# Stores split by half, later LoRA rows of layer 1, and its identity added on VectorE, in a four-layer residual kernel

**Profile.** One profiled execution on the slowest core, in us unless ns is written; L12 is line 12 of the kernel. 1 busy time (PEld: TensorE's weight loads), 2 busy tenths in 40 slices (PEclk: granted clock), 3 DMA queues, 4 the chain that ended last, 5 costly groups with the idle time before them and its releaser, 6 DMA issues.

```text
span 119.9 us, 1384 instructions; the slowest of 8 cores (112.0 to 119.9 us)
## 1 busy us (share of the span) xinstructions
PE 95.1 (79%) x538; PEld 70.0 (58%) x538; DVE 44.8 (37%) x71; ACT 35.3 (29%) x49; POOL 44.5 (37%) x51
## 2 busy tenths in 40 slices
PE   4697999899739919999999999999999999800000
PEld 4554888688427809999999999733333346400000
DVE  5252858466991077998790211011011111000000
ACT  4124555447640099695501110100101010200000
POOL 2014998899898463173303030335370000000000
PEclk9999999999975695999999999999999999997555
DMA  2989999989989999969999998369999981111110
GB/s 56 217 269 298 359 303 323 256 239 239 265 260 254 232 404 320 285 120 328 322 342 306 342 336 260 148 150 339 344 295 288 368 338 53 52 51 51 50 49 29
DMA packets 6656, 28.60 MB, mean 239 GB/s; under 512 B 866, under 2 KB 1242, under 8 KB 4730
## 3 DMA queue, kind: packets, MB, share of 16 engines
q0 software_dynamic: 2928, 17.89, 47.2%
q1 hardware_dynamic: 3722, 10.63, 30.4%
HBM read 27.45 MB, written 1.05 MB: 238 GB/s over the span
## 4 chain that ended last, share of the span: by engine, by line
PE 50%; POOL 16%; DMA 15%; ACT 3%; issue 3%; SPq 1%; POOLq 0%
PE psum L780 23%; PE psum L750 13%; DMA a_stage<-a,index_sb 8%; DMA raw<-wa 7%; POOL a_stage L331 7%; PE psum L754 6%; POOL raw L352 5%; PE psum L738 4%; POOL w_stage L331 2%; ACT upper L422 2%; PE psum L708 2%; POOL b_stage L331 1%; PE psum L766 1%; PE psum L765 1%; ACT a_split L428 1%
## 5 line engine op out<-in xcount | busy, mean ns | idle before, releaser
L331 POOL DMA_INDIRECT raw<-w,index_sb x17 | 17.1, 1008 | 30.6 <-PE psum L754 19.2
L780 PE MATMUL psum<-raw,x 128*64 128x512 f32 (+1 forms) x160 | 27.7, 507 | 0.0
L549 DVE TENSOR_TENSOR lower<-raw,upper 128x1024 fp32r<-128x1024 f32 x15 | 18.4, 1245 | 9.0 <-ACT upper L422 7.3
L780 PEld LDWEIGHTS psum<-raw,x 128*64 128x64 f32 x160 | 11.4, 137 | 16.0 <-issue 12.8
L422 ACT CAST upper<-raw 128x1024 fp32r<-128x1024 f32 x15 | 15.4, 1049 | 9.3 <-POOL raw L352 9.3
L620 DVE TENSOR_TENSOR raw<-raw,ident_plain 128x256 f32<-128x256 f32 x15 | 6.0, 423 | 30.8 <-DMA raw<-w,index_sb 30.8
L700 PE MATMUL psum<-upper,xs 128*128 128x512 f32 x56 | 15.2, 412 | 1.9 <-ACT upper L422 1.9
L352 POOL TENSOR_TENSOR raw<-raw,ident_plain 128x128 f32<-128x128 f32 x16 | 12.4, 780 | 11.1 <-DMA raw<-first 6.6
L700 PEld LDWEIGHTS psum<-upper,xs 128*128 128x128 f32 x56 | 10.8, 198 | 5.3 <-issue 3.0
L750 PE MATMUL psum<-x,upper 128*128 128x256 f32 x64 | 10.3, 284 | 0.0
L700 PE MATMUL psum<-lower,xs 128*128 128x512 f32 x28 | 8.7, 429 | 2.0 <-DVE lower L549 2.0
(11 more groups left out here) (65 smaller groups left out, 80.6 us busy)
## 6 DMA issues: line engine op xcount, KB each, us to landing
raw<-wa SPq DMA_DIRECT2D x15, 512.0 KB, 6.6
raw<-xt SPq DMA_DIRECT2D x3, 256.0 KB, 7.5
out<-raw SPq DMA_DIRECT2D x3, 256.0 KB
raw<-first SPq DMA_DIRECT2D x1, 555.5 KB, 4.8
raw<-w,index_sb POOLq DMA_INDIRECT x17, 11.6
raw<-first SPq DMA_DIRECT2D x1, 256.0 KB, 6.7
out<-raw SPq DMA_DIRECT2D x2, 128.0 KB
a_stage<-a,index_sb POOLq DMA_INDIRECT x8
```

Source lines behind the costliest of these rows:

```text
L331: return nc.gpsimd.indirect_dma_start(out=to, out_offset=None, in_=table, in_offset=bass.IndirectOffsetOnAxis(ap=index_sb[0:rows_in, colum ...
L549: nc.vector.tensor_tensor(split(chunk, LO), raw_chunk(chunk), split(chunk, HI), ALU.subtract).then_inc(w_lo, 1)
L780: op = nc.tensor.matmul(y2_ps(b, n)[h * ROWS:(h + 1) * ROWS], x2[:, k, b * ROWS:(b + 1) * ROWS], raw_chunk(chunk)[:, h * BANK + cols.start ...
```

**Old kernel.**

- time, median of 3 runs: 121.66 us (121.32 to 122.2)
- the profiled execution's own time: 122.17 us
- its span on the slowest core (core 3): 119.9 us
- spans of the eight cores: 112.0 to 119.9 us
- mean granted TensorE clock, core 3: 0.913
- busy on core 3: TensorE, VectorE, ScalarE, GpSimd: 95.1, 44.8, 35.3, 44.5 us
- moved by DMA: 28.60 MB, mean 239 GB/s

**Computes.**

```python
def _L0_cond_ref(x, weight, bias, lora_a_weights, lora_b_weights, scaling_factors, adapter_id):
    base = jnp.einsum('bsi,oi->bso', x, weight) + bias
    low = jnp.einsum('bsi,bri->bsr', x, lora_a_weights[adapter_id])
    delta = jnp.einsum('bsr,bor->bso', low, lora_b_weights[adapter_id])
    return base + scaling_factors[adapter_id][:, None, None] * delta

def _L1_cond_ref(x, adapter_ids, base_weight, base_bias, lora_A_w, lora_B_w):
    result = jnp.einsum('bsd,od->bso', x, base_weight) + base_bias
    h = jnp.einsum('bsd,brd->bsr', x, lora_A_w[adapter_ids])
    return result + jnp.einsum('bsr,bor->bso', h, lora_B_w[adapter_ids])

def _L2_cond_ref(x, weight, adapter_ids):
    return jnp.einsum('bsi,boi->bso', x, weight[adapter_ids])

def _L3_cond_ref(x, weights, condition):
    return jnp.einsum('bct,bcd->bdt', x, weights[condition])

x = x + _L0_cond_ref(x, ..., itok_B_1_7)
x = x + _L1_cond_ref(x, itok_B_6_15, ...)
x = x + _L2_cond_ref(x, L2_cond_weight, itok_B_3_7)
x = x + _L3_cond_ref(x, L3_cond_weights, itok_B_0_15)
return x
```

**Patch.**

- Stores: each store of [2 halves, 64 rows, 512 columns] becomes two stores of [64 rows, 512 columns], one for each half. Of the very last part, VectorE makes the copy from PSUM, and ScalarE issues the second half's store. Results get a place of their own, which they share with x2 and with xs, the tokens of layer 0.
- LoRA rows of layer 1: GpSimd gathers all four blocks of A after folding chunks 6 and 7, and ScalarE and VectorE split them only after x1.
- The identity of chunks 8 to 15 is added by VectorE instead of GpSimd, with a semaphore of its own.
- Slots: 24 raw slots instead of 20 and 10 upper slots instead of 12, with another assignment of layer 2's pairs to slots. GpSimd issues pairs 0, 1 and 2 once chunks 13, 14 and 15 have landed, and each later pair once the pair three before it has landed.

```diff
--- before.py
+++ after.py
@@ -45,16 +45,20 @@
 CHUNKS = FIRST2 + B * KT
-SLOT_OF_PAIR = {0: FIRST2, 1: FIRST2 + 2, 2: 0, 3: None, 4: 2, 5: 4, 6: 6, 7: 8, 8: 10, 9: 12, 10: 14,
-                11: FIRST2, 12: FIRST2 + 2, 13: 0, 14: 2, 15: 4}
-FRONT = 3
-AFTER = {11: 0, 12: 1, 13: 2, 14: 4, 15: 5}
-RAWS, UPPERS = 20, 12
+SLOT_OF_PAIR = {0: FIRST2, 1: FIRST2 + 2, 2: FIRST2 + 4, 3: FIRST2 + 6, 4: 0, 5: 2, 6: 4, 7: 6, 8: None, 9: 8, 10: 10,
+                11: 12, 12: 14, 13: FIRST2, 14: FIRST2 + 2, 15: FIRST2 + 4}
+FRONT = 8
+AFTER = {13: 0, 14: 1, 15: 2}
+RAWS, UPPERS = 24, 10
 AHEAD = 3
+FOLDED_LATE = 8
+PAIRS_AHEAD = 3
 PAIRS_OF = KT // 2
 PAIRS2 = B * PAIRS_OF - 1
 SINGLES = (CHUNKS - 2, CHUNKS - 1)
@@ -108,8 +112,9 @@
         xs = sb("xs", [P, KT, 2, TOK], F32R)
-        x2 = sb("x2", [P, KT, TOK], F32)
+        xs_at = nc.sbuf_base - 8 * KT * TOK
+        x2 = nc.alloc_sbuf_tensor_at("x2", [P, KT, TOK], F32, offset=xs_at)
+        results = nc.alloc_sbuf_tensor_at("results", [P, B * BANK], F32, offset=xs_at + 4 * KT * TOK)
         x1 = sb("x1", [P, KT, 2, TOK], F32R)
@@ -191,7 +196,7 @@
         ident_zero, ident_ready = sem("ident_zero"), sem("ident_ready")
         mix_zero, ones_ready, fills_ready = sem("mix_zero"), sem("ones_ready"), sem("fills_ready")
-        folded, w2_folded, w3_ready = sem("folded"), sem("w2_folded"), sem("w3_ready")
+        folded, folded_late, w2_folded, w3_ready = sem("folded"), sem("folded_late"), sem("w2_folded"), sem("w3_ready")
         x_hi, x_lo = sem("x_hi"), sem("x_lo")
         first_right_hi, first_right_lo = sem("first_right_hi"), sem("first_right_lo")
         w_hi, w_lo = sem("w_hi"), sem("w_lo")
@@ -206,7 +211,7 @@
         y0_done, left_rows, right_rows = sem("y0_done"), sem("left_rows"), sem("right_rows")
         mix_done, x1_hi, x1_lo = sem("mix_done"), sem("x1_hi"), sem("x1_lo")
         y1_done, x2_ready = sem("y1_done"), sem("x2_ready")
-        y2_done, out_ready, stored = sem("y2_done"), sem("out_ready"), sem("stored")
+        y2_done, out_ready, last_ready, stored = sem("y2_done"), sem("out_ready"), sem("last_ready"), sem("stored")
         PARTS = [[slice(0, BANK)]] * (B - 1) + [[slice(0, BANK // 2), slice(BANK // 2, BANK)]]
@@ -239,7 +244,7 @@
         def result(b, n):
-            return raw[:, b * BANK + PARTS[b][n].start:b * BANK + PARTS[b][n].stop]
+            return results[:, b * BANK + PARTS[b][n].start:b * BANK + PARTS[b][n].stop]
         def landed(chunk):
             if chunk < FIRST2:
@@ -273,6 +278,17 @@
                 used(eng, FIRST2 + 2 * AFTER[pair] + second)
             elif SLOT_OF_PAIR[pair] < FIRST2:
                 used(eng, SLOT_OF_PAIR[pair] + second)
+        LAST_PART = (B - 1, len(PARTS[B - 1]) - 1)
+        def out_ready_at(b, n):
+            return (last_ready, 1) if (b, n) == LAST_PART else (out_ready, parts_before(b) + n + 1)
+        def store(eng, b, n, h):
+            cols = PARTS[b][n]
+            eng.dma_start(out[b][:, h * BANK + cols.start:h * BANK + cols.stop],
+                          result(b, n)[h * ROWS:(h + 1) * ROWS]).then_inc(stored, 16)
         block = ctx.enter_context(nc.Block())
@@ -319,11 +335,12 @@
             load(*range(10, FIRST2))
             place_biases(1)
             for b in range(B):
-                for n, cols in enumerate(PARTS[b]):
-                    sp.wait_ge(out_ready, parts_before(b) + n + 1)
-                    sp.dma_start(out[b].rearrange("r (h n) -> h r n", h=2)[:, :, cols],
-                                 result(b, n)).then_inc(stored, 16)
-            sp.wait_ge(stored, 16 * parts_before(B))
+                for n in range(len(PARTS[b])):
+                    sp.wait_ge(*out_ready_at(b, n))
+                    store(sp, b, n, 0)
+                    if (b, n) != LAST_PART:
+                        store(sp, b, n, 1)
+            sp.wait_ge(stored, 16 * NB * parts_before(B))
         @block.gpsimd
         def _(pool):
@@ -354,6 +371,8 @@
             def load_w2(pair):
                 chunk = FIRST2 + 2 * pair
                 slot_free(pool, chunk + 1)
+                if pair >= PAIRS_AHEAD:
+                    pool.wait_ge(*landed(chunk - 2 * PAIRS_AHEAD))
                 gather(raw_chunk(chunk, 2), w2, IX_W2 + pair).then_inc(w2_in[pair], 16)
             def load_single(chunk):
@@ -370,32 +389,24 @@
             pool.wait_ge(index_ready, 1)
             fold(1)
             gather_a(0, 0)
+            gather_a(0, 1)
             fold(2)
-            gather_a(0, 1)
+            gather_a(0, 2)
             fold(3)
-            gather_a(0, 2)
+            gather_a(0, 3)
             fold(4)
-            gather_a(0, 3)
             gather_b(0)
+            gather_w3(0)
             fold(5)
-            gather_w3(0)
             gather_w3(1)
-            fold(6)
-            gather_a(1, 0)
-            gather_a(1, 1)
-            fold(7)
-            gather_a(1, 2)
-            gather_a(1, 3)
-            fold(8)
+            fold(6, 7)
+            for b in range(B):
+                gather_a(1, b)
             gather_b(1)
-            fold(9, 10)
-            fold(11, 12)
-            load_w2(0)
-            fold(13)
-            load_w2(1)
-            fold(14)
-            load_w2(2)
-            fold(15)
+            for pair in range(PAIRS_AHEAD):
+                pool.wait_ge(*landed(13 + pair))
+                load_w2(pair)
             for pair in range(3, PAIRS2):
                 load_w2(pair)
             for chunk in SINGLES:
@@ -417,7 +428,10 @@
             def weights(*chunks):
                 for chunk in chunks:
-                    act.wait_ge(folded, converted(chunk))
+                    if chunk < FOLDED_LATE:
+                        act.wait_ge(folded, converted(chunk))
+                    else:
+                        act.wait_ge(folded_late, converted(chunk) - FOLDED_LATE)
                     used(act, chunk - UPPERS)
                     nc.scalar.copy(split(chunk, HI), raw_chunk(chunk)).then_inc(w_hi, 1)
@@ -468,8 +482,9 @@
             def move_out(b):
                 for n in range(len(PARTS[b])):
-                    act.wait_ge(y2_done, parts_before(b) + n + 1)
-                    nc.scalar.copy(result(b, n), y2_ps(b, n)).then_inc(out_ready, 1)
+                    if (b, n) != LAST_PART:
+                        act.wait_ge(y2_done, parts_before(b) + n + 1)
+                        nc.scalar.copy(result(b, n), y2_ps(b, n)).then_inc(out_ready, 1)
             take_x(0)
             act.wait_ge(folded, 1)
@@ -483,31 +498,31 @@
             weights(5)
             bias_upper()
             lora_a(0)
-            weights(6)
+            weights(6, 7)
+            move_low(0)
             lora_b(0)
-            move_low(0)
-            weights(7)
             low_again(0)
-            weights(8)
-            lora_a(1)
-            weights(9, 10)
+            weights(8, 9)
             take_rows(0)
-            weights(11)
+            weights(10)
             take_sums()
             take_rows(1)
             take_x1(0, 0)
             take_x1(0, 1)
             take_x1(1, 0)
             take_x1(1, 1)
-            weights(12, 13, 14)
+            lora_a(1)
+            weights(11, 12)
             lora_b(1)
             move_low(1)
-            weights(15)
             low_again(1)
+            weights(13, 14, 15)
             for n in range(4):
                 take_x2(n)
             for b in range(B):
                 move_out(b)
+            act.wait_ge(*out_ready_at(*LAST_PART))
+            store(act, *LAST_PART, 1)
         @block.vector
         def _(dve):
@@ -611,6 +626,12 @@
                 nc.vector.tensor_tensor(x1_of(t, h, LO), mix_ps(t, h).rearrange("p (k n) -> p k n", n=P),
                                         x1_of(t, h, HI), ALU.subtract).then_inc(x1_lo, 1)
+            def fold(*chunks):
+                for chunk in chunks:
+                    dve.wait_ge(*landed(chunk))
+                    diag = diagonal(chunk)
+                    nc.vector.tensor_tensor(diag, diag, ident[:, :], ALU.add).then_inc(folded_late, 1)
             def fold_w2(*pairs):
                 for pair in pairs:
                     dve.wait_ge(*landed(FIRST2 + 2 * pair))
@@ -625,6 +646,7 @@
                 nc.vector.tensor_tensor(diag, diag, ident[:, :], ALU.add).then_inc(w2_folded, 1)
             fills()
+            dve.wait_ge(ident_ready, 1)
             first_upper()
             take_x(0)
             gather_indices()
@@ -639,27 +661,34 @@
             weights(5)
             bias_lower()
             lora_a(0)
-            weights(6)
+            weights(6, 7)
+            take_low(0)
             lora_b(0)
             mix_matrices()
-            take_low(0)
-            weights(7, 8)
-            lora_a(1)
-            weights(9, 10)
-            weights(11)
+            fold(8, 9)
+            weights(8)
+            fold(10)
+            weights(9)
             take_sums()
             take_rows()
```

(11 more changed lines are left out.)

**Outcome.** The edit saved 12.6% of the run time.

The kernel takes 106.3 us (median of 4 runs, 105.89 to 107.16) where it took 121.63 us (median of 4 runs): the ratio is 0.8744, 95% interval 0.8681 to 0.8807. The profiled execution took 106.25 us, with a span of 104.5 us on the slowest core, now core 6. Some executions of any of these kernels are slow, with one die behind the other at a lower granted clock or over 1.5% above the fastest, and ratios leave them out; the profiled execution before is one of them, by a little (its dies' medians are 116.0 and 114.9 us).

A forecast was written before the change was run, and what follows sets the result against it. The prediction took the kernel to be bound by the stores behind the last matmul and the feeding of TensorE between its first two layers: 121.66 - 12 - 3 = 106.7 us, predicted as 106.5 us, range 103 to 111.

The forecast's parts named there:

- the tail: Behind the last matmul: 15.3 us at a DMA share of 0.12 shrinks to 3 to 4 us, saving about 12 us.
- the front: Between TensorE's first two layers: moving LoRA gathers and their conversion later returns most of its 2.6 and 2.0 us waits, about 3 us.
- the outer dimension of a store's pattern: Output stores: this dimension, 2 before, is spread over engines; with 64 plain rows per half all 16 engines should carry it.
- gathers that starve layer 2: Layer 2: a case in which gathers starve it or the front gives nothing, for 110.5 us.
- the larger number of slots: Gather queue: more slots remove its waits, 19.2 us for layer 1, which are off TensorE's path; counted as nothing.
- VectorE's folds: VectorE takes on eight folds of at most 0.42 us each, in a stretch where it has idle time.

**Why the prediction was right, and which terms were off.**

The forecast was 106.5 us (103 to 111), made of two terms: 12 us less behind the last matmul (the tail), and 3 us less ahead of it (the front, where TensorE waited between its first two layers). The kernel took 106.3 us instead of 121.6.

**The main cause: the shape of the stores.** The forecast took it that the outer dimension of a store's pattern is what is spread over the DMA engines. No row of before shows that; the runs bear it out for the two shapes that they have. Before, each store's output pattern had the two halves of the row as its outer dimension, and behind the last gather the DMA engines worked at a share of 0.12 to 0.13, 2 of 16, and at 51 GB/s. Split into two stores of 64 plain rows, with nothing else changed, the old kernel took 110.2 us instead of 121.3 (ratio 0.9079, interval 0.8892 to 0.9267). With only the unsplit stores put back into the new kernel, it took 116.4 us, and its tail was 15.9 us again. In the new kernel's last stretch, where only stores of 64 rows run, the share reached 0.9 of all 16 engines. So the stores are worth 11.1 us in the old kernel and about 10 us in the new one, of a gain of 15.3.

The small packets give the same two numbers. The first line is of the whole kernel before, the second with only the stores split, and the third of the new kernel's last stretch (core 6, 99.5 to 105 us), where only the last four stores run:

```profile
DMA packets 6656, 28.60 MB, mean 239 GB/s; under 512 B 866, under 2 KB 1242, under 8 KB 4730
```
```profile
DMA packets 6806, 28.60 MB, mean 265 GB/s; under 512 B 1016, under 2 KB 1392, under 8 KB 4880
```
```profile
DMA packets 320, 0.26 MB, mean 48 GB/s; under 512 B 64, under 2 KB 320, under 8 KB 320
```

Four stores of 64 rows have 64 packets under 512 B, 16 each. The split turns 5 stores into 10, which then have 160, and it adds 150; so the 5 stores before had 10, 2 each. The size does not decide it, since stores of 128 KB are among both the 5 and the 10. No run tries an outer dimension other than 2 and 64, so what another size gives is not shown.

**The tail's size.** It was forecast to leave 3 to 4 us of its 15.3, an estimate for which the forecast named no row, and 3.8 us are left, on the slowest core and on the mean of the eight: from TensorE's end at 100.7 us, 0.42 us of copy, an issue, and a store of 64 KB that lands in 2.1 to 2.2 us.

**The front: right in the sum, partly by luck.** The forecast took 3 us, most of the 4.6 us of waits that it named on the slowest core (2.6 us for ScalarE at the mix, 2.0 us for the last chunk of layer 0). Everything but the shape of the stores was worth 3.6 us: 110.2 us with the stores alone split, 106.6 us with the whole change. But two steps behind that number were off, in opposite directions.

First, TensorE gained more in front. On the mean of the eight cores the mix started at 36.3 instead of 41.4 us, 5.1 us earlier, and layer 2 at 67.3 instead of 72.9 us. With GpSimd's order and the split of layer 1's rows put back, the mix was 3.2 to 3.7 us later; with the identity of layer 1 back on GpSimd, it was 1.1 to 1.6 us later. Together, 4.3 to 5.3 us, these account for it.

Second, the forecast let the gain run through to the end, and named gathers that starve layer 2 only for the top of its range. They do starve it. Layer 2 is fed by DMA engines that are full (a share of 0.99 from 55 to 96 us on the slowest core). VectorE adds the identity to the last gathered chunk at 97.3 us on the mean of the cores, as before (97.1), and TensorE now waits 3.0 us in layer 2 where it waited for nothing. A second profile of the new kernel has 96.4 us and 1.7 us. TensorE's mean end moved from 100.6 to 98.8 us, or 97.9 in that second profile, so the gathers took back about half of the gain: 3.3 of 5.1 us, or 2.0 of 4.7. The run with the order put back says the same: its mix was over 3 us late, its waits in layer 2 were down to 0.25 us, and TensorE ended only 0.3 to 1.2 us later.

The slowest core gained 3.9 us up to TensorE's end (104.6 to 100.7), more than the mean's 1.8. That is chance in good part: in the profile before, one core trailed the mean by 4.0 us, and in the two profiles of the new kernel the slowest trails by 1.9 and 3.4 us.

**Slots and pairs in flight.** The forecast counted nothing for the larger number of slots. With the old ones the gather queue waited for slots (19.2 us for those of layer 1), and the DMA share between 70 and 77 us fell to 0.58 to 0.90; with the new ones it is 0.96 or more on every core, even in the run with GpSimd's order put back. So the slots keep the engines full. What this is worth in time was not run alone and stays open: the last gathered chunk came at 97.1 us before, at 97.7 us with the stores alone split, and at 96.4 and 97.3 us in the two profiles of the whole change, and no run has the early front with the old slots. The limit of three pairs in flight neither helps nor harms by what can be seen: without it the kernel took 106.5 us, against 106.6.

**VectorE's folds.** They were forecast at up to 0.42 us each, in idle time, and at no gain. One took 0.29 us. Moving all eight back to GpSimd gave 107.1 us against 106.6, with intervals that overlap, a mix 1.1 to 1.6 us later, and a mean end of TensorE 1.0 to 1.8 us later. So they have a part in the early front, and how much of the time they carry stays open.

**Not run alone:** the second queue and VectorE's copy of the last part. With the stores split but without these two the tail was 4.2 us on the mean of the eight cores, against 3.8 us with them, so by this difference they are worth about 0.4 us.

**What to carry to other kernels.**

When all compute engines are done and the span goes on, read the DMA share of that stretch as a number of engines: here 0.12 meant 2 of 16, and the 2 stood as the outer dimension of the store's pattern. Stores with 64 rows in that place reached 0.9 of all 16 engines and took 11.1 us off the kernel, even at the price of two DMAs instead of one, so try that first.

Such a slow store can hide for a while: here the store queue had a share of 0.022 beneath the loads, from 84 to 100 us, and its 15.3 us showed only when they had ended. Once it is gone, ask what the next limit is before counting on a faster front; here the gathers took back about half of it, 3.3 of 5.1 us or 2.0 of 4.7.

**What the runs showed of the hardware.**

The stores of before, at 2 of 16 engines, moved 51 GB/s once the gathers had ended, by which an engine did about 25 GB/s, and they made little progress while the gathers filled the engines. On core 3 before, the store queue moved 0.14 MB between 84 and 100 us, though the first two batches, 0.52 MB, had been copied out by 84.6 and 91.5 us. The lines are of that window (queue, packets, MB, share):

```profile
q0 software_dynamic: 803, 4.78, 87.7%
q1 hardware_dynamic: 66, 0.14, 2.2%
```

Stores at full rate may not be free either: with them the last gathered chunk was ready later than with the confined ones, at 96.4 and 97.3 us against 95.2 in the new kernel, and at 97.7 against 97.1 in the old (means of eight cores). Two profiles of one kernel differ by 0.9 us in this figure, so the size, somewhere from half a microsecond to two, is not firm.

The granted clock had a part in the front that the forecast did not count. On core 3 before, TensorE waited 0.80 and 2.02 us for chunk 7's halves, and its matmuls of 128x512 then took 0.63 us each, where those at 41.4 us took 0.39:

```profile
35.16 1.22 PE L700 MATMUL psum<-lower,xs 128*128 128x512 f32 x2 [2.02 <-DVE lower L549]
36.17 0.63 PE L728 MATMUL psum<-b_hi,low_split 128*128 128x512 f32 x1
...
41.42 0.39 PE L729 MATMUL psum<-b_lo,low_ones 128*128 128x512 f32 x1
```

The granted clock of that core was 0.76 of full speed from 30 to 45 us before: 1.00 up to 34 us, 0.62 from 34 to 35 us, within the wait of 2.02 us, 0.50 from 35 to 41 us, and 1.00 from 42 to 44 us. It was 1.00 through the whole stretch after, as these lines of core 3 show, first before and then after:

```profile
30.00:45.00 15.00, 9.60 (x31) 6.88 (x29) 8.67 (x15) 6.36 (x10) 11.46 (x14) 0.76 0.98 283
```
```profile
30.00:45.00 15.00, 13.70 (x89) 12.03 (x88) 12.81 (x25) 10.54 (x17) 6.36 (x7) 1.00 0.95 269
```

So on that core the slower matmuls came on top of the waits, and layer 2 starts there 9.3 us earlier after the change (67.6 instead of 76.9 us), against 5.5 us on the mean. It is not this core or this execution alone. In the same 15 us the granted clock was 0.76 to 0.89 on seven of the eight cores before, and 0.83 to 0.89 on four with only the stores split. It was 0.89 on two with GpSimd's order put back into the new kernel, and 1.00 on all eight in both profiles of the new kernel. No run changes the waits without the clock or the clock without the waits, so it is not shown that the waits made it fall.
